# Later layers' keys and values computed in the flow stage, rotary causal masks as 32x32 tile products, and a new order of turns

### What does this kernel compute?

```python
def _L2_xattn_ref(q, k, v, Wq, bq, Wk, bk, Wv, bv, Wo, bo):
    ...
    qh = _apply_rope(proj(q, Wq, bq))
    kh = _apply_rope(proj(k, Wk, bk))
    vh = proj(v, Wv, bv)
    scores = jnp.einsum('bhld,bhtd->bhlt', qh, kh) / jnp.sqrt(jnp.float32(hd))
    causal_mask = jnp.tril(jnp.ones((L, L), dtype=bool))
    scores = jnp.where(causal_mask, scores, -jnp.inf)
    probs = jax.nn.softmax(scores, axis=-1)
    ...
def _L3_xattn_ref(query, key, value, Wq, Wk, Wv, Wo):
    ...
    q = (query @ Wq.T).reshape(B, L, H, D) * scale
    k = (key @ Wk.T).reshape(B, -1, H, D)
    v = (value @ Wv.T).reshape(B, -1, H, D)
    scores = jax.nn.sigmoid(jnp.einsum('blhd,bshd->bhls', q, k))
    ...
x = x + jnp.tanh(g_xattn[0]) * _L0_xattn_ref(_layernorm(x, axis=-1), ctx_1024, ctx_1024, ...)
x = x + jnp.tanh(g_ffn[0]) * _L0_ffn_ref(_layernorm(x, axis=-1), ...)
...
x = x + jnp.tanh(g_xattn[2]) * _L2_xattn_ref(_layernorm(x, axis=-1), ctx_1024, ctx_1024, ...)
x = x + jnp.tanh(g_ffn[2]) * _L2_ffn_ref(_layernorm(x, axis=-1), ...)
x = x + jnp.tanh(g_xattn[3]) * _L3_xattn_ref(_layernorm(x, axis=-1), ctx_1024, ctx_1024, ...)
x = x + jnp.tanh(g_ffn[3]) * _L3_ffn_ref(_layernorm(x, axis=-1), ...)
```

### Which lines change?

Layer 2's keys and values and layer 3's keys and values are computed at the head of the flow stage, ahead of the transpose of its normed rows, and stay in SBUF: VB has three layers' values, and the keys of layer 3 and the spread queries and keys lie in parts of G.P. The rotated weights, which the turned keys need, are made there too. ScalarE moves three of the results and VectorE turns and spreads the keys of layer 2 after the first norm. The causal masks of the rotary scores are written by sixteen products of 32x32 tiles with 512 columns each, for which only the 32 rows of one tile are read. The weights' order in memory, one load of constants, the clearing of VB, and the strings ORDER and WARM are adapted; 127 unused matmuls stand in place of 130.

```diff
     "tensor": (
-        "0101010000110110001011001001000110001101101000111010100110010101111100100011010010010101010110101101"
-        "01101001100110010010001001100000010101111101110110111010110011010101"
+        "0100110000110110001001100010001000110011011011010001110101010100101011111001000110101000110011011001"
+        "1101010011001100100101000100010000110111111101011011010110011000111"
...
 WARM = (
-    ("01200003", "010001211010111000", "00040", "6450040", "100241", "56000000000", "00000", "3121"),
-    ("10002010", "141000010011300104", "65330", "6000010", "050021", "20000000000", "04015", "0000"),
+    ("02111100", "130300200003201002", "20230", "6303000", "022301", "50000000000", "00000", "1032"),
+    ("10003000", "320000001000111002", "65300", "6300010", "053021", "01000000000", "33002", "1303"),
...
+STEP = 2 * P - 32
+CONST16_ITEMS = [("ident", P), ("causal_T", P), ("step", STEP), ("step_T", STEP)]
+FIRST_CONSTS16 = 2 * P
...
-    c16["causal"] = np.where(k > q, NEVER, 0.0)
-    c16["causal_T"] = c16["causal"].T
+    c16["causal_T"] = np.where(k > q, NEVER, 0.0).T
+    apart = np.arange(STEP)[None, :] - (P - 32) - np.arange(P)[:, None] % 32
+    c16["step"] = np.where(apart > 0, NEVER, 0.0)
+    c16["step_T"] = np.where(apart < 0, NEVER, 0.0)
...
-            G.blocks8, G.keys8 = sb(n("blocks8"), [QUADS, P]), sb(n("key_blocks8"), [QUADS, P])
             G.nmax8, G.nmaxT = sb(n("minus_maxima_by_quad"), [QUADS, 32]), sb(n("minus_maxima_T"), [P])
-            G.VB = sb(n("VB"), [PER, QUADS, 4 * 40])
+            G.VB = sb(n("VB"), [3, QUADS, 4 * 40])
             G.P = sb(n("P"), [HEADS, P])
+            G.k8_3 = G.P[:, 0, :]
+            G.blocks8, G.keys8 = G.P[:, 4:8, :], G.P[:, 8:12, :]
...
+                def tiled_masks(G, step):
+
+                    seen.wait_ge(loads["steps_loaded"], 16)
+                    for qd in range(QUADS):
+                        for i in range(4):
+                            own, turn = slice(32 * i, 32 * i + 32), (i + qd) % 4
+                            rows = slice(32 * turn, 32 * turn + 32)
+                            at = P - 32 - 32 * i
+                            mm(G.psum[own, qd, :], ident16[rows, rows], step[rows, at:at + P].unsqueeze(1).broadcast_to([32, 4, P]),
+                               start=True, stop=False, tile_position=(32 * turn, 32 * i))
...
                 def turned_scores(G):
 
-                    whole = C16("causal_T")
-                    fill(G, G.b[0])
-                    masks(G, (0,), whole)
-                    claim(G.b[1])
-                    masks(G, (1,), whole)
-                    yield
-                    claim(G.b[2])
                     bank = G.b[3]
                     claim(bank)
                     pe.transpose(bank.t[:, 0:P], flat(G.nmax8[:, :, :]), ident).then_inc(*bank.hand("scalar"))
-                    masks(G, (2,), whole)
-                    yield
-                    claim(bank)
-                    masks(G, (3,), whole)
+                    yield
+                    fill(G, G.b[0])
+                    for bank in G.b[1:4]:
+                        claim(bank)
+                    tiled_masks(G, C16("step_T"))
                     seen.wait_ge(*G.q_spread.next())
                     for qd in range(QUADS):
                         quad_product(G, qd, G.k8, G.blocks8, False, False)
...
                     seen.wait_ge(loads["layer1_loaded"], 16)
                     if G is groups[0]:
                         fp4_maxima_T(G)
-                        rotated_weights(G)
                     small_kv(G, 1)
...
                 def turned_attention(G):
 
                     seen.wait_ge(loads["w1_2_loaded"], 16)
-                    seen.wait_ge(*shared["rotated"])
-                    small_kv(G, 2)
-                    yield
                     norm_T(G, 1)
                     yield
                     small_q(G, 2)
@@ -787,7 +793,7 @@
                     fill(G, G.b[0])
                     for bank in G.b[1:4]:
                         claim(bank)
-                    masks(G, range(QUADS), C16("causal"))
+                    tiled_masks(G, C16("step"))
...
                 def sigmoid_attention(G):
 
-                    small_kv(G, 3)
-                    yield
                     norm_T(G, 1)
...
+                def early_kv(G):
+
+                    seen.wait_ge(loads["rows_loaded"], 16)
+                    seen.wait_ge(loads["layer1_loaded"], 16)
+                    if G is groups[0]:
+                        rotated_weights(G)
+                        yield
+                    bank = G.b[0]
+                    claim(bank)
+                    mm(bank.t[:, 0:P], ones_row, R("bv2"), start=True, stop=False)
+                    mm(bank.t[:, 0:P], G.ctxT[:, 0, :], W("wv2"), start=False, stop=True).then_inc(*bank.hand("scalar"))
+                    G.v2_ready = bank.last
+                    bank = G.b[3]
+                    claim(bank)
+                    mm(bank.t[:, 0:P], W("wk3"), G.ctxT[:, 0, :], start=True, stop=True)
+                    mm(bank.t[:, P:2 * P], G.ctxT[:, 0, :], W("wv3"), start=True, stop=True).then_inc(*bank.hand("scalar"))
+                    G.kv3_ready = bank.last
+                    yield
+                    claim(G.b[1])
+                    seen.wait_ge(*shared["rotated"])
+                    small_T(G, G.b[1], W("wk2"), G.ctxT, 1)
+                    yield
                 def flow_ffn(G):
 
                     seen.wait_ge(loads["flow_loaded"], 16)
                     seen.wait_ge(loads["consts_loaded"], 16)
+                    yield from early_kv(G)
                     norm_T(G, 2)
...
-                    seen.wait_ge(*shared["rotated"])
-                    yield from turned(G, 0, G.k8[:, :], V("bk2"), 1)
-                    spread_turned(G.keys8[:, :, :], G.k8[:, :], G.k_spread)
-                    yield
                     yield from turned(G, 3, G.q8[:, :], V("bq2"), 0)
...
-                    seen.wait_ge(*bank.filled["vector"].next())
-                    dve.tensor_copy(G.k8[:, :], bank.t[:, 0:P]).then_inc(*bank.emptied["vector"].up())
-                    yield
                     spread(G, 3, G.blocks8[:, :, :], None)
...
+                    seen.wait_ge(loads["consts_loaded"], 16)
+                    seen.wait_ge(*shared["rotated"])
+                    yield from turned(G, 1, G.k8[:, :], V("bk2"), 1)
...
-                    pool.memset(G.VB[:, :, :, :], 0.0)
+                    pool.memset(G.VB[:, 0, :, :], 0.0)
...
+                    pool.memset(G.VB[:, 1:3, :, :], 0.0).then_inc(more_cleared, 1)
...
                 def flow_ffn(G):
 
                     seen.wait_ge(loads["vectors_loaded"], 16)
+                    seen.wait_ge(more_cleared, 2)
+                    if G is groups[0]:
+                        rotated_weights(G)
+                        yield
+                    store_small_v(G, 0, 2)
+                    yield
+                    bank = G.b[3]
+                    seen.wait_ge(*bank.filled["scalar"].next())
+                    act.activation(G.k8_3[:, :], bank.t[:, 0:P], ACT.Copy).then_inc(*astep.up())
+                    store_v3 = G.VB[:, 2, :, :].rearrange("p q (j k) -> p q j k", j=4)[:, :, :, 0:8]
+                    act.activation(store_v3, bank.t[:, P:2 * P].rearrange("p (q j d) -> p q j d", q=QUADS, j=4), ACT.Copy)\
+                        .then_inc(*bank.emptied["scalar"].up())
+                    yield
                     copy_T(G, 2)
```

More of the change, by code:

```diff
@@ L52 @@
     "tensor": (
-        "0101010000110110001011001001000110001101101000111010100110010101111100100011010010010101010110101101"
-        "01101001100110010010001001100000010101111101110110111010110011010101"
+        "0100110000110110001001100010001000110011011011010001110101010100101011111001000110101000110011011001"
+        "1101010011001100100101000100010000110111111101011011010110011000111"
     ),
     "vector": (
[L57 to L60, removed]
+        "0101010101000100000010010001f11111111110f000000011100f0110111001011ff110f00100ff00fff101f01011101000"
+        "1f01f001010111010000001f000010101f0010f101011f1111101001f1f10f11f1f00011f0011f11fff1111100f0000f0111"
+        "1110000000010011111110011010000000101010011110011001011101111111f00000000100001010100010101110110111"
+        "1111111000000011011011011010101101001110011"
     ),
     "gpsimd": (
-        "01010101f01fffffffffff0fff10100f11"
+        "010101010ffff1ffffffff0fff10f10101"
     ),
     "scalar": (
-        "0000001101011100f11010011100100000011001101101100110101010111011100000001111011011010011010001011000"
-        "10100010110110f101110011010101"
+        "00011100000100f1111010010100001001000011011011011011001101010011110111000000101111101010011010000111"
+        "001000100111101001110011010011f"
     ),
@@ L96 @@
     ("down1", PAIRS1 * P), ("shared_down1", SHARED1),
-    ("wk2", 128), ("wv2", 128), ("wq2", 128), ("wo2", 128),
```

(34 more changed lines are left out.)

11 lines of the change are left out of this document (4 added, 7 removed).

### What did one profiled run look like?

How to read it: one execution, slowest core, us unless ns; L and a number is a source line. 1 busy time by engine, 2 the same in 40 slices (tenths; PEclk the granted TensorE clock), 3 DMA queues, 4 the chain that set the end, 5 groups by cost and what they waited for, 6 DMA issues and landing times.

```text
span 187.9 us, 4148 instructions; the slowest of 8 cores (183.3 to 187.9 us)
## 1 busy us (share of the span) xinstructions
PE 158.4 (84%) x1678; PEld 122.2 (65%) x1679; DVE 118.4 (63%) x380; ACT 75.9 (40%) x213; POOL 28.2 (15%) x45
## 2 busy tenths in 40 slices
PE   7889998989999986989999899999999997725013
PEld 2774766867768674769767556879999995401002
DVE  0242889814334786875888995475455564599992
ACT  3123899573634521535302603352333324703031
POOL 4110000101001011012104896610000101110000
PEclk9999999999969999996999999999999999985555
DMA  4989999900000000000000000000000000000000
GB/s 95 207 244 360 326 326 331 341 39 0 3 0 0 3 0 3 3 0 5 0 3 0 0 3 0 3 0 2 3 0 2 3 0 0 3 0 0 0 0 28
DMA packets 3332, 11.00 MB, mean 59 GB/s; under 512 B 753, under 2 KB 1905, under 8 KB 2930
## 3 DMA queue, kind: packets, MB, share of 16 engines
q1 hardware_dynamic: 3314, 10.74, 18.5%
HBM read 10.61 MB, written 0.13 MB: 57 GB/s over the span
## 4 chain that ended last, share of the span: by engine, by line
PE 59%; DVE 25%; DMA 5%; ACT 4%; issue 3%; SPq 2%; POOL 1%; DVEq 0%
PE banks L950 8%; PE banks L961 7%; PE banks L459 5%; PE banks L473 5%; DMA weights_sb<-in_weights 5%; PE banks L914 2%; PE banks L541 2%; PE banks L681 2%; ACT PT L1524 2%; PE banks L503 2%; DVE P L1069 2%; PE banks L535 2%; POOL rstd L1396 1%; PE banks L885 1%; PE banks L508 1%
## 5 line engine op out<-in xcount | busy, mean ns | idle before, releaser
L1396 POOL TENSOR_TENSOR rstd<-mean_var,minus_half 128x1 f32<-128x1 f32 x16 | 8.8, 552 | 129.7 <-DVE mean_var L1003 129.7
L459 PE MATMUL banks<-consts_sb 128*128 128x256 bf16 x130 | 23.5, 279 | 1.1 <-ACT PT L1524 0.7
L1583 ACT ACTIVATE PT<-banks,vectors_sb 128x128 f32<-128x128 f32 x32 | 9.8, 364 | 18.0 <-PE banks L961 18.0
L961 PE MATMUL banks<-xnT,weights_sb 128*128 128x128 f32 x128 | 16.7, 276 | 0.0
L950 PE MATMUL banks<-weights_sb,PT 128*128 128x128 f32 x128 | 16.6, 276 | 0.0
L1270 DVE TENSOR_SCALAR PT<-banks,vectors_sb 128x128 f32<-128x128 f32 x32 | 9.7, 346 | 10.1 <-PE banks L961 10.1
L459 PEld LDWEIGHTS banks<-consts_sb 128*128 128x128 bf16 x130 | 12.3, 102 | 5.5 <-issue 2.5
L950 PEld LDWEIGHTS banks<-weights_sb,PT 128*128 128x128 f32 x128 | 15.3, 192 | 0.2
L961 PEld LDWEIGHTS banks<-xnT,weights_sb 128*128 128x128 f32 x128 | 15.4, 192 | 0.0
L1473 ACT ACTIVATE P<-banks,minus_maxima 128x128 f32<-128x128 f32 x32 | 11.4, 397 | 1.7 <-DVE minus_maxima L1051 1.7
L1445 ACT ACTIVATE PT<-banks,vectors_sb 128x128 f32<-128x128 f32 (+2 forms) x18 | 6.4, 361 | 8.5 <-PE banks L473 6.3
(11 more groups left out here) (295 smaller groups left out, 375.5 us busy)
## 6 DMA issues: line engine op xcount, KB each, us to landing
weights_sb<-in_weights SPq DMA_DIRECT2D x1, 2372.0 KB, 22.1
weights_sb<-in_weights SPq DMA_DIRECT2D x1, 2304.0 KB, 27.5
weights_sb<-in_weights SPq DMA_DIRECT2D x1, 1546.0 KB, 13.4
weights_sb<-in_weights SPq DMA_DIRECT2D x4, 256.0 KB, 4.8
weights_sb<-in_weights SPq DMA_DIRECT2D x2, 512.0 KB, 9.0
setup_weights<-in_setup_w SPq DMA_DIRECT2D x1, 960.0 KB, 15.5
consts_sb<-in_consts SPq DMA_DIRECT2D x1, 520.0 KB, 10.6
weights_sb<-in_weights SPq DMA_DIRECT2D x1, 161.0 KB, 9.4
```

What stands on the lines that cost most here:

```text
L459: mm(bank.t[:, 0:WARM_COLS], ident16, cst16[:, 0:WARM_COLS], start=True, stop=True)
L961: last = mm(bank.t[:, half * P:(half + 1) * P], W("w1_2")[:, at:at + P], G.xnT[:, 0, :], start=True, stop=True)
L1396: pool.tensor_tensor(G.rstd[:, :], G.mean_var[:, :, 1], minus_half[:, :], ALU.pow).then_inc(*G.from_pool.up())
L1583: ins = act.activation(G.PT[:, (e % 2) * 8 + c, :], bank.t[:, (c - 2) * P:(c - 1) * P], ACT.Relu, bias=V("b1_2")[:, at:at + 1])
```

### What were the times without the change?

| | |
|---|---|
| time, median of 3 runs | 189.84 us (189.83 to 191.88) |
| the profiled execution: its time | 190.04 us |
| the profiled execution: span of its slowest core | 187.9 us (cores 183.3 to 187.9) |
| TensorE busy | 158.4 us, 84% of the span |
| TensorE weight loads | 122.2 us, 65% |
| VectorE busy | 118.4 us, 63% |
| ScalarE busy | 75.9 us, 40% |
| GpSimd busy | 28.2 us, 15% |
| chain that ended last | PE 59%, DVE 25%, DMA 5%, ACT 4%, issue 3% |
| matmuls with an unused result (line 459) | 130, 23.5 us |

### What happened to the run time?

The edit cost 1.2% of the run time.

The changed kernel took 192.63 us (median of 20 runs), the kernel before 190.67 us (median of 20 runs on the same chips). The ratio is 1.0115, with a 95% interval of 1.0079 to 1.0150: by that ratio 2.2 us slower. In some launches of either kernel the cores of one die stand at a low granted clock for tens of microseconds; ratios are taken without those launches, and without launches that took over 1.5% more than the fastest of their kernel.

The account below looks back on a forecast made before the run. TensorE was taken to bound the kernel from layer 1's experts through top-p, VectorE sharing turned attention's chain. Gains of 4.3 us less charges of 2.0 and 0.2 us gave net 2.1 us on 189.84: 187.7 us, range 185.0 to 191.0.

Parts of the forecast that it names:

- a term put at nothing: Stretches outside the touched stages: the prediction lists no gain or charge for them in its sum.
- Mask sets of 1.04 us become 0.5 us: Rotary score masks: sixteen tile products with 512 columns take about 0.5 us instead of 1.04 us for four identity products.
- Of the four sets' 2.0 us, 1.4 us lie on the path: Rotary score masks: 0.5 us saved in each of four sets, of which 1.4 us counts on the path.
- The turned keys leave the second group's path, 1.4 us: Second group's turned attention: VectorE's key sum and spread, 0.66 and 0.68 us, no longer precede the turned queries; saves 1.4 us.
- Layer 3's keys and values leave the expert stream, 0.8 us: Expert stream: taking out layer 3's key and value products, pairs of passes of 0.2 to 0.4 us, saves 0.8 us.
- the charge for GpSimd: Top-p stage: it needs fp4 weights GpSimd rounds late, but new turns start it earlier; charged only 0.2 us.
- Flow is charged 2.0 us, and the rotated weights give 0.7 us back: net +1.3 us: Flow stage: added TensorE products and ScalarE copies cost 2.0 us; block stage: rotated weights leaving it save about 0.7 us.
- Net −2.1 us: Whole kernel: net gain of 2.1 us on 189.84 us; within 2% had chance 0.72, faster by over 2% 0.20.
- The way to the slow side: Early keys and values cost flow 3.5 us and lower its clock, tile products run serially: 194 us; over 2% slower: 0.08.

### Why was the prediction wrong, and what the change did?

The prediction was 187.7 us, a gain of 2.1 us, within 185.0 to 191.0. The changed kernel took 192.63 us against 190.67 us, ratio 1.0115 (1.0079 to 1.0150): 2.2 us slower by that ratio and above the range. The step that failed is a term put at nothing: whatever TensorE does outside the touched stages was taken to stay as it was. One such stretch became 3.55 us longer than the change's work makes it. The second step that failed is a size: flow and block attention were charged 1.3 us net and took 2.83 us more.

**The main cause is TensorE's instruction stream, not the work of the change.** In the changed kernel a 16 KB piece of TensorE's instructions is being brought while the burst of 128 value products of 32x32 (256 instructions in 1.29 us) of the second group's block attention runs, and TensorE then stands still, 1.96 to 2.38 us on seven of eight cores, for all but the first 0.3 to 0.4 us with its operand ready; the kernel before has 0.39 us there. At the end of the idle time or just behind it the granted clock falls to half, the 1.2 GHz level, for 3.4 to 6.8 us. The stretch from the experts' norm of group 0 to the turned attention's norm of group 1 took 28.43 us on core 7 and 26.9 to 30.8 us over all cores. With 24 small unused matmuls put at TensorE's start, which move every later instruction by 48 places and change nothing else in the program, it took 24.9 us on all eight cores, the idle time was 0.39 us on each, and no clock fell between 70 and 110 us. The three other stages stayed equal to 0.02 us on core 7. That is 3.55 us on this core. The median span of a core went from 187.45 to 185.05 us, level with the 185.15 us of the kernel before. The ratio went from 1.0115 to 0.9897 (0.985 to 0.9943), but rests on two launches with the shift; two more took 191.65 and 192.46 us.

What of this mechanism is shown, and what isn't. Shown: the position in the stream makes the difference, with the same work behind it; in the changed kernel the long idle time comes where the transfer starts during the burst (0.85 to 1.01 us after its first instruction, seven cores), is short where it starts before (0.35 us before, one core, 0.89 us idle), and TensorE resumes 2.36 to 2.68 us after the transfer's start in all eight. With a shift of 256 instructions the idle time came back on the five cores whose transfer started 1.06 to 1.47 us into the burst (2.09 to 2.62 us), and not on the three whose transfer started ahead of it. With a shift of 64 instructions it was gone there, but TensorE stood up to 0.70 us inside another burst of 32x32 tiles, and the median span of a core was 186.85 us. Not shown: the converse. The kernel before, shifted by 84 and by 44 instructions, got no such idle time (ratios 0.9997 and 0.9988), for its transfers then start 3.4 to 4.2 and 1.0 to 1.6 us ahead of the burst; and unshifted it has a transfer 0.35 to 1.04 us into the burst with the usual 0.39 us of idle time. The changed kernel with keys and values made late again has one 0.88 to 1.16 us into the burst, on all eight cores, and 0.39 us too. So a transfer during the burst is not sufficient. That the missing piece is then needed only later would explain this, but was only argued. What sets the moment of a transfer is open, and so is whether the idle time by itself brings the clock down.

The Trainium skill, in "Runtime: NRT & Kernel Launch", section "Instruction fetch mechanics", says that instructions are refilled in 16 KiB blocks of 256 instructions through a DMA queue of their own, and that crossing a block's border is mostly hidden. The traces agree on the 16 KB pieces (13 transfers, 0.21 MB) and on the queue. They differ on the hiding: most of 1.96 to 2.38 us was in the open here, behind instructions that go by every 5 ns (1.29 us for 256), and the measurement decides.

**The steps of the prediction, each with what it measured** (on cores with the full clock, the changed kernel with its stream shifted by 48 instructions against the kernel before; where nothing else is said, core 7):

- *Mask sets of 1.04 us become 0.5 us.* Right: sixteen tile products took 0.44 us. The row for them, from the changed kernel:

```profile
103.39 0.44 PE L562 MATMUL banks<-consts_sb 32*32 32x512 bf16 x16
```

  The Trainium skill, in "TensorE: Matmul & The Clock Gate", section "Measured speedup vs the span model", puts a pack of tile products at the duration of one plus about 4 ns for each further one. One 128x512 mask product of the kernel before took 380 ns, so by that rule, as an estimate, sixteen take 0.44 us, as measured.

- *Of the four sets' 2.0 us, 1.4 us lie on the path.* Too much. The kernel before spread the second set over VectorE's maxima as filler. With tile masks alone, in the old order, the kernel saved 0.54 us up to the second group's norm, then stood 1.46 us idle on the maxima, and took 21.29 us for the rest of the turned stretch against 21.13. So 0.4 us is left of the 1.4 us. Whether they gain more in the new order isn't shown, as no run has the new order with the old masks.
- *The turned keys leave the second group's path, 1.4 us.* The right mechanism, and too small. The second group's turned stretch went from 21.13 to 18.58 us, 2.55 us less. With keys and values made late again it took 21.29 us on a core at full clock, so all of the 2.55 us, and 0.16 us more, hangs on making them early. TensorE then waited 2.16 us for the turned queries, against 0.86 us with early keys.
- *Layer 3's keys and values leave the expert stream, 0.8 us.* Nearly: the stretch from the top-p stage through the sigmoid attention went from 43.54 to 42.91 us, 0.63 us, the charge for GpSimd included. Made late again, it takes 43.52 us.
- *Flow is charged 2.0 us, and the rotated weights give 0.7 us back: net +1.3 us.* Too low. Flow and block attention together took 38.25 us instead of 35.42, +2.83 us. Of this the early keys and values are 1.62 us (with them put back late it is 36.63 us), and 1.21 us are the rotated weights and the new order. The 0.7 us were no gain: the weights moved within this same stretch, from the block stage to the flow stage.
- *Net −2.1 us.* With the stream shifted a core at full clock changes by 2.83 − 0.63 − 2.55 − 0.63 = −0.98 us, about half of the forecast gain; the gap is mainly the flow stage. What turned this gain into a loss is the term that wasn't in the sum, +3.55 us on core 7 in the stretch of the experts.
- *The way to the slow side* was named as a longer flow stage, a lower clock there and tile products one after another, 194 us. The time lies near it by luck, for another reason: the clock in the flow stage stayed full (1.00), the tile products take the 0.44 us counted on, and the clock fell some 45 us after that stage began.

The 0.9897 of the shifted kernel would be 2.0 us, more than the 0.98 us of a core at full clock. The time is that of the slowest core. In the profiled execution before, two of eight cores had lost time to half clock around 51 and 85 us and were the longest (187.3 and 187.9 us); in the two launches on which the 0.9897 rests no core is above 186.0 us. But in two others of the shifted kernel the longest cores took 189.4 and 190.3 us. So 0.98 us is shown for the change's own work, and the rest of the 2.0 us probably depends on which cores lose their clock in a launch; no run settles that.

### What carries over to other kernels?

If a change makes an unchanged stretch longer, look there for idle time of TensorE ended by "issue" with its operand ready and a 16 KB instruction transfer within it, above all behind a burst of many small tile products; then shift the stream by a few unused instructions before you judge the change. Here 48 instructions took the median span of a core from 187.45 to 185.05 us, and with 64 it was 186.85 us, so such a shift is redone for every new version of the stream and read core by core. And before you make a filler faster, see which wait it fills: masks in 0.44 us instead of 1.04 gained nothing where TensorE waited for VectorE anyway.

### What did the runs show of the hardware?

- TensorE seems to run out of instructions at times. Behind 256 instructions in 1.29 us it stood still for 1.96 to 2.38 us, most of it with its operand ready, and resumed 2.36 to 2.68 us after a 16 KB instruction transfer had started; a shift of the stream by 48 instructions left 0.39 us. With a shift of 64 it stood 0.46 to 0.70 us on four cores inside a shorter burst, 32 score products of 32x32 tiles.
- Idle times of TensorE of 1.46 us and more were mostly followed by a stretch at half the granted clock. Behind 1.96 to 2.38 us (instructions), 1.46 us (VectorE's maxima) and 2.16 us (turned queries) the granted clock was at the 1.2 GHz level within 3 us on seven or all of the eight cores, for 3.4 to 10.2 us. It is no fixed rule: with tile masks alone and the stream shifted, the same 1.46 us was followed by it on five cores and not on three, and an idle time of 1.36 us ahead of the second group's normed rows in the block attention, at 72 to 75 us in the kernel before, was not followed by it on any core within 8 us.
- What the half clock costs, from the changed kernel's stretch of the experts against the 24.88 us with the stream shifted, less the longer idle time: 0.8 to 0.9 us on the three cores that had 3.4 us of it (27.29 to 27.70 us), and 1.8 to 2.3 us on the three that had 6.8 us (28.43 to 28.74 us). On core 7 this is 3.55 us, of which 1.57 us is the longer idle time (1.96 − 0.39) and the other 2.0 us the half clock.
